# A decoder's first attention with keys as weights, and its expert choice by channel

### What does this kernel compute?

```python
# layer 0 attention: 32 heads of 8 channels, causal, with ALiBi of one slope
scores = jnp.einsum('bhqd,bhkd->bhqk', q, k) / jnp.sqrt(8.)
scores = jnp.where(causal, scores, -10000.) + alibi * m
out = jnp.einsum('bhqk,bhkd->bhqd', softmax(scores), v) @ W_proj + b_proj
...
# layer 0 cross attention: 8 heads of 32 channels/tokens, keys and values are ctx
...
# layer 1 FFN: base product and the 2 best of 8 experts of rank 16
base = jnp.einsum('btd,od->bto', x, weight)
logits = jnp.einsum('btd,ed->bte', x, router_w)
topk_vals, topk_idx = jax.lax.top_k(softmax(logits), 2)
w_dense = scatter(topk_vals / topk_vals.sum(-1), topk_idx)
Ax = jnp.einsum('nd,erd->ner', x_flat, lora_A)
out = base + jnp.einsum('ner,ne,eor->no', Ax, w_dense, lora_B) * 2.
```

### Which lines change?

- Layer 0 attention, P stages: the keys (`ks`, unmasked) are the weights and masked queries (`qt` times the head mask, written to `kz` by GpSimd) move, four matmuls of 512 columns in place of sixteen of 128. GpSimd's stages l0_k become l0_qz.
- Layer 0, S stages: four matmuls of 512 columns in place of eight of 256; the same for the S stages of the cross attention.
- In the S and P stages of the layer 0 attention the mask is the first thing that is written to the banks (`start=True`), and the waits for queries and keys stand behind it.
- Layer 1 FFN: the logits get 14 columns of their own (6 of them zeros, stage m_a). A new stage m_g makes the rank activations by channel and the logits once more. The choice is max, sum of the two best times a factor, match_replace and a comparison on VectorE; ScalarE takes tanh of all 8 logits against the mean of the two best. The factors, spread over 16 ranks each, are transposed, and VectorE multiplies them with the rank activations behind the transpose.
- l1_qkv is split in l1_qk and l1_vv, c_qg in c_q and c_gt (the gate, now after the value products), and the statistics behind l1_o and c_o are stages of their own.
- All five lists and the banks of the stages are new. TensorE's list asks for 26 matmuls of zeros where it asked for 41, and GpSimd widens batch 1's context (`own.1`) behind the four l0_qz. The lists of ScalarE and VectorE, and the middle of TensorE's, are left out below.

```diff
 PE_ORDER = """
-l0_qk0.0:01*9 l0_qk1.0:23 l0_S0.0:46 l0_vv.1:0 l0_qk0.1:13 l0_qk1.1:45 l0_mx0.0:6 l0_vv.0:7 l0_S1.0:02 l0_P0.0:64 l0_mx1.0:2*4 l0_P1.0:06 l0_S0.1:24
-l0_V0a.0:0 l0_V0b.0 l0_S1.1:46 l0_V1a.0 l0_V1b.0 l0_mx0.1:1 bias.0:2 l0_P0.1:40 l0_o.0:3 l0_mx1.1:2*1 l0_P1.1:64 x0_S0.0:20 l0_V0a.1:6 l0_V0b.1
...
-c_S0.0:62 c_xT.1:0 c_f.0:1 c_f.1:4*1 c_qg.1:01 c_S0.1:26 c_mx.0:4 c_P0.0:04 c_mx.1:2*2 c_P0.1:06 c_V0a.0:3 c_V0b.0 c_V0a.1:2*3 c_V0b.1 c_o.0:3*1
-c_o.1:6*3 m_xT.0:7 m_a.0:2*3 m_xT.1:3 m_a.1:7*1 m_x.0:6*1 m_b.0:3*1 m_x.1:2*2 m_o.0 m_b.1:3 m_o.1
+l0_qk0.0:01*7 l0_S0.0:24*1 l0_qk1.0:06 l0_qk0.1:17 l0_qk1.1:23 l0_S1.0:40 l0_mx0.0:6 l0_vv.1:7 l0_vv.0:6 l0_S0.1:42 l0_P0.0:60 bias.0:4 l0_mx1.0:5
+l0_P1.0:62 l0_S1.1:40 l0_V0a.0:6 l0_V0b.0 l0_V1a.0 l0_V1b.0 l0_mx0.1:7*1 l0_P0.1:02 l0_o.0:7*1 l0_mx1.1:6 l0_P1.1:42 x0_S0.0:60 l0_V0a.1:4 l0_V0b.1
...
+l1_o.1:1 c_q.0:2 c_f.0:3 c_xT.1:0 c_S0.0:64 c_f.1:1*1 c_q.1:0*1 c_gt.1:3 c_S0.1:64 c_mx.0:1 c_P0.0:20 c_mx.1:4*3 c_P0.1:62 c_V0a.0:5 c_V0b.0
+c_V0a.1:4 c_V0b.1 c_gt.0:5*1 c_o.0:2*1 c_o.1:3 m_xT.0:2*1 m_a.0:4*2 m_g.0:5 m_xT.1:2 m_x.0:3 m_a.1:6 m_g.1:2 m_b.0:7 m_x.1:5 m_b.1:4 m_o.0 m_o.1
 """
...
 POOL_ORDER = """
-own.0 l0_k0.0 own.1 l0_k1.0 l0_k0.1 l0_k1.1 xb0.0 xb0.1 l0_ln.0 l0_ln.1 w_n0.0 x0_ln.0 x0_ln.1 f_ln.0 f_ln.1 xb1.0 xb1.1 w_n1.0 c_rms.0 l1_ln.0
-c_rms.1 l1_ln.1 c_ln.0 c_ln.1 m_ln.0 m_ln.1
+own.0 l0_qz0.1 l0_qz0.0 l0_qz1.0 xb0.0 xb0.1 l0_qz1.1 own.1 l0_ln.0 l0_ln.1 x0_ln.0 w_n0.0 x0_ln.1 f_ln.0 f_ln.1 xb1.1 w_n1.0 xb1.0 c_rms.0 c_rms.1
+l1_ln.1 l1_ln.0 c_ln.0 c_ln.1 m_ln.0 m_ln.1
 """
 SP_ORDER = """
-x_qk.0 x_qk.1 t_s.0 w_v.0 load_r.0 t_k.0 w_p.0 load_r.1 w_dn.0 w_gu0.0 load_m.0 w_o1.0 w_kvc.0 w_gu1.0 w_m.0 w_qv1.0 w_qgc.0 w_decay.0 load_m.1 out.0
+x_qk.0 t_s.0 x_qk.1 load_r.0 t_k.0 w_v.0 load_r.1 w_p.0 w_dn.0 w_gu0.0 load_m.0 w_o1.0 w_kvc.0 w_gu1.0 w_m.0 load_m.1 w_qv1.0 w_qgc.0 w_decay.0 out.0
 out.1
 """
...
+        def by_rank(tile):
+
+            return tile.rearrange("p (e r) -> p e r", e=E)
+
+        def spread(of_expert):
+
+            return of_expert.unsqueeze(2).broadcast_to([128, E, R])
...
-                    nc.gpsimd.tensor_scalar(st[w.u][:, 17:18], st[w.u][:, 12:13], 0.5, None, ALU.mult).then_inc(half_factor_ready[w.u], 1)
+                    nc.gpsimd.tensor_scalar(st[w.u][:, 17:18], st[w.u][:, 12:13], -0.5, None, ALU.mult).then_inc(half_factor_ready[w.u], 1)
...
-                elif stage in ("l0_k0", "l0_k1"):
+                elif stage in ("l0_qz0", "l0_qz1"):
                     k = int(stage[-1])
 
-                    wait_freed(pool, w, f"l0_qk{k}", 1)
-                    nc.gpsimd.tensor_tensor(kz[u][:, 4 * k:4 * k + 4, :], ks[u][:, k, :].unsqueeze(1).broadcast_to([128, 4, 128]),
-                                            head8.unsqueeze(2).broadcast_to([128, 4, 128]), ALU.mult).then_inc(kz_ready[u], 1)
+                    wait_freed(pool, w, f"l0_qk{k}")
+                    nc.gpsimd.tensor_tensor(kz[u][:, 4 * k:4 * k + 4, :], qt[u][:, k, :].unsqueeze(1).broadcast_to([128, 4, 128]),
+                                            head8.unsqueeze(2).broadcast_to([128, 4, 128]), ALU.mult).then_inc(qz_ready[u], 1)
...
                 elif stage == "m_a":
 
+                    slot = wait_full(act, w, "m_g")
+                    wait_use(act, w, rstd_ready, NORM_USE["c"])
                     wait_use(act, w, gap_ready, 1)
-                    wait_use(act, w, half_factor_ready, 2)
-                    nc.scalar.activation(st[u][:, 20:22], st[u][:, 18:20], ACT.Tanh, scale=st[u][:, 17:18]).then_inc(half_gap_ready[u], 1)
-                elif stage == "m_b":
+                    nc.scalar.activation(st[u][:, 42:50], at_bank(slot)[:, 128:128 + E], ACT.Tanh, bias=st[u][:, 18:19], scale=st[u][:, 12:13])\
+                      .then_inc(bank_free[slot], 1)
+                elif stage == "m_g":
 
                     slot = wait_full(act, w, stage)
-                    nc.scalar.activation(gb[u][:, 128:256], at_bank(slot)[:, 0:128], ACT.Copy).then_inc(bank_free[slot], 1)
+                    nc.scalar.activation(gb[u][:, 0:128], at_bank(slot)[:, 0:128], ACT.Copy).then_inc(ranks_ready[u], 1)
...
                 elif stage == "m_a":
 
                     s = wait_full(dve, w, "m_a")
-                    logits = at_bank(s)[:, E * R:E * R + E]
+                    logits = at_bank(s)[:, PAD:PAD + E]
                     link(nc.vector.max(st[u][:, 24:32], logits))
-                    nc.vector.tensor_tensor(st[u][:, 18:20], st[u][:, 24:26], st[u][:, 25:23:-1], ALU.subtract).then_inc(gap_ready[u], 1)
-                    link(nc.vector.max_index(ix[u][:, :], st[u][:, 24:32], logits))
-                    link(nc.vector.tensor_copy(st[u][:, 32:34], ix[u][:, 0:2]))
-                    link(nc.vector.tensor_tensor(st[u][:, 40:56].rearrange("p (i e) -> p i e", i=2), iota8.unsqueeze(1).broadcast_to([128, 2, E]),
-                                                 st[u][:, 32:34].unsqueeze(2).broadcast_to([128, 2, E]), ALU.is_equal))
+                    wait_use(dve, w, half_factor_ready, 2)
+                    nc.vector.scalar_tensor_tensor(st[u][:, 18:19], st[u][:, 24:25], st[u][:, 25:26], st[u][:, 17:18], ALU.add, ALU.mult).then_inc(gap_ready[u], 1)
+
+                    link(nc.vector.memset(st[u][:, 26:32], 0.0))
+                    link_freed(nc.vector.match_replace(st[u][:, 64:64 + PAD + E], st[u][:, 24:32], at_bank(s)[:, 0:PAD + E], TAKEN), w, "m_a")
+                    nc.vector.tensor_scalar(st[u][:, 34:42], st[u][:, 64 + PAD:64 + PAD + E], TAKEN, None, ALU.is_equal).then_inc(chosen_ready[u], 1)
+                elif stage == "m_t":
+
+                    wait_freed(dve, w, "m_g")
+                    wait_use(dve, w, chosen_ready, 1)
+                    nc.vector.scalar_tensor_tensor(by_rank(wx[u][:, :]), spread(st[u][:, 42:50]), 1.0, spread(st[u][:, 34:42]), ALU.add, ALU.mult)\
+                      .then_inc(spread_ready[u], 1)
                 elif stage == "m_b":
 
-                    s = place(w, "m_a")
-                    wait_use(dve, w, half_gap_ready, 1)
-                    chosen = st[u][:, 40:56].rearrange("p (i e) -> p i e", i=2)
-                    link(nc.vector.scalar_tensor_tensor(chosen, st[u][:, 20:22].unsqueeze(2).broadcast_to([128, 2, E]), 1.0, chosen, ALU.add, ALU.mult))
-                    link(nc.vector.tensor_tensor(st[u][:, 56:64], st[u][:, 40:48], st[u][:, 48:56], ALU.add))
-                    nc.vector.tensor_tensor(gb[u][:, 0:128].rearrange("p (e r) -> p e r", e=E),
-                                            at_bank(s)[:, 0:E * R].rearrange("p (e r) -> p e r", e=E),
-                                            st[u][:, 56:64].unsqueeze(2).broadcast_to([128, E, R]), ALU.mult).then_inc(bank_free[s], 1)
+                    wait_use(dve, w, ranks_ready, 1)
+                    s = wait_full(dve, w, "m_b")
+                    nc.vector.tensor_tensor(gb[u][:, 128:256], at_bank(s)[:, 0:128], gb[u][:, 0:128], ALU.mult).then_inc(bank_free[s], 1)
...
-            def add_mask(slots, mask, full):
+            def begin_with_mask(slots, mask):
 
                 for rows in range(4):
                     for g in range(4):
-                        ins = nc.tensor.matmul(bank(slots, g)[32 * rows:32 * rows + 32, :], group(identb, g)[:, 32 * g:32 * g + 32],
-                                               group(mask, g)[:, rows, :].unsqueeze(1).broadcast_to([32, 4, 128]),
-                                               start=False, stop=True, skip_group_check=True)
-                        if full and rows == 3 and g % 2:
-                            ins.then_inc(bank_full[slots[g // 2]], 1)
+                        nc.tensor.matmul(bank(slots, g)[32 * rows:32 * rows + 32, :], group(identb, g)[:, 32 * g:32 * g + 32],
+                                         group(mask, g)[:, rows, :].unsqueeze(1).broadcast_to([32, 4, 128]),
+                                         start=True, stop=False, skip_group_check=True)
 
             def flat(keys, g, first, n):
                 return group(keys, g)[:, first:first + n, :].rearrange("p i n -> p (i n)")
@@ -878,20 +894,22 @@
             def queries0(w, stage):
 
                 k, slots, u = int(stage[-1]), quad(w, stage), w.u
-                for i in (0, 2):
-                    for g in range(4):
-                        nc.tensor.matmul(bank(slots, g)[:, 128 * i:128 * i + D], group(qb[u], g)[:, k, :], flat(kzb[u], g, 4 * k + i, 2),
-                                         start=(i == 0), stop=False, skip_group_check=True)
-                add_mask(slots, alibi_qk, True)
+                begin_with_mask(slots, alibi_qk)
+                wait_use(pe, w, qb_ready, 1 + k)
+                wait_use(pe, w, kb_ready, 1 + k)
+                for g in range(4):
+                    ins = nc.tensor.matmul(bank(slots, g), group(qb[u], g)[:, k, :], flat(kzb[u], g, 4 * k, 4), start=False, stop=True, skip_group_check=True)
+                    if g % 2:
```

(93 more changed lines are left out.)

55 lines of the change are left out of this document (25 added, 30 removed).

### Where does the old version spend its time?

The page is one execution under the profiler, slowest core; times in us unless marked ns, Lnnn a source line. Parts: engine busy times, 40 slices in busy tenths (PEclk is TensorE's granted clock), DMA queues, the critical chain, the costliest instruction groups (busy, mean ns, idle before and its releaser), DMA issues.

```text
span 114.5 us, 3497 instructions; the slowest of 8 cores (112.4 to 114.5 us)
## 1 busy us (share of the span) xinstructions
PE 101.3 (88%) x1479; PEld 74.2 (65%) x1479; DVE 76.8 (67%) x155; ACT 45.2 (40%) x97; POOL 30.5 (27%) x70
## 2 busy tenths in 40 slices
PE   6989966999979989989999998999999978999920
PEld 2569524557657657766989986987676657555710
DVE  0079563498489779960896587667845890998581
ACT  5055461831770882396008531212125438302200
POOL 8915689004200020430010001740056000006030
PEclk9999998599999999999999999999999999999999
DMA  3999715427356365173000000000000000000002
GB/s 93 260 246 301 267 41 167 119 115 268 53 216 185 87 243 112 77 246 135 0 0 6 0 0 0 3 6 0 0 0 6 0 0 6 0 0 0 6 0 92
DMA packets 3041, 9.61 MB, mean 84 GB/s; under 512 B 593, under 2 KB 1106, under 8 KB 2898
## 3 DMA queue, kind: packets, MB, share of 16 engines
q1 hardware_dynamic: 3026, 9.38, 26.4%
HBM read 9.12 MB, written 0.26 MB: 82 GB/s over the span
## 4 chain that ended last, share of the span: by engine, by line
PE 67%; POOL 7%; DMA 6%; DVE 6%; ACT 4%; issue 4%; SPq 1%; POOLq 1%; ACTq 0%; DVEq 0%
PE psum L853 14%; PE psum L1147 9%; PE psum L846 7%; PE psum L990 7%; DMA xr<-in_xr 6%; PE psum L935 4%; PE psum L1008 3%; POOL own L444 3%; PE psum L833 3%; PE psum L892 3%; PE psum L919 3%; ACT pb L487 3%; POOL kz L455 2%; PE psum L869 2%; PE psum L839 2%
## 5 line engine op out<-in xcount | busy, mean ns | idle before, releaser
L634 DVE TENSOR_REDUCE nh<-psum 128x8 bf16<-128x1024 f32 (+1 forms) x20 | 23.6, 1213 | 6.5 <-PE psum L869 4.5
L402 POOL TENSOR_TENSOR st<-st,start 128x1 f32<-128x1 f32 x14 | 8.2, 587 | 53.0 <-DVE st L642 52.7
L833 PE MATMUL psum<-zeros 128*128 128x512 bf16 x41 | 13.7, 436 | 1.0 <-DVE zeros L597 1.0
L487 ACT ACTIVATE pb<-psum,start 128x1024 f32<-128x1024 f32 x8 | 8.6, 1111 | 7.7 <-PE psum L898 7.7
L1147 PE MATMUL psum<-xt,w_gu 128*128 128x128 f32 x88 | 10.4, 277 | 0.3 <-ACT xt L475 0.3
L1147 PEld LDWEIGHTS psum<-xt,w_gu 128*128 128x128 f32 x88 | 10.0, 192 | 0.8 <-ACT xt L475 0.6
L475 ACT ACTIVATE xt<-psum 128x256 f32<-128x256 f32 x8 | 3.1, 384 | 17.7 <-PE psum L839 17.7
L668 DVE STREAM_TRANSPOSE kz<-psum 128x512 f32<-128x512 f32 x6 | 4.2, 706 | 6.2 <-PE psum L1008 3.4
L487 ACT ACTIVATE pb<-psum 128x1024 f32<-128x1024 f32 x8 | 7.8, 1025 | 0.5 <-PE psum L924 0.4
L990 PE MATMUL psum<-pb,v 128*32 128x128 f32 x192 | 6.9, 288 | 0.8 <-ACT pb L487 0.8
L833 PEld LDWEIGHTS psum<-zeros 128*128 128x128 bf16 x41 | 3.8, 107 | 5.1 <-issue 2.9
(11 more groups left out here) (157 smaller groups left out, 201.0 us busy)
## 6 DMA issues: line engine op xcount, KB each, us to landing
w_gu<-in_w_gu SPq DMA_DIRECT2D x2, 704.0 KB, 4.5
decay<-in_w_decay SPq DMA_DIRECT2D x1, 1024.0 KB, 6.0
dn<-in_w_dn SPq DMA_DIRECT2D x1, 896.0 KB, 11.6
qv<-in_w_qv SPq DMA_DIRECT2D x1, 896.0 KB, 5.6
start<-in_start SPq DMA_DIRECT2D x2, 416.0 KB, 4.4
xr<-in_xr SPq DMA_DIRECT2D x2, 384.0 KB, 8.7
kvo<-in_w_kvc SPq DMA_DIRECT2D x1, 768.0 KB, 4.9
wm<-in_w_m SPq DMA_DIRECT2D x1, 520.0 KB, 4.2
```

The lines of the kernel that those rows point to most:

```text
L402: nc.gpsimd.tensor_tensor(st[w.u][:, factor:factor + 1], st[w.u][:, held:held + 1], minus_half, ALU.pow).then_inc(rstd_ready[w.u], 1)
L487: nc.scalar.activation(pb[:, p, :], at_bank(s), ACT.Exp, bias=bias, scale=scale).then_inc(bank_free[s], 1)
L634: nc.vector.tensor_reduce(dst, at_bank(s).rearrange(dims, **kw), AX.X, ALU.max, negate=True).then_inc(bank_free[s], 1)
L833: nc.tensor.matmul(at_bank(first)[:, 0:512], zeros, zeros.unsqueeze(1).broadcast_to([128, 4, 128]), start=True, stop=True, skip_group_chec ...
```

### How long did it take before?

| | |
|---|---|
| time, median of 3 runs | 117.85 us (116.43 to 117.95) |
| profiled execution, its own time | 116.41 us |
| profiled execution, span of the slowest core (core 6) | 114.5 us; the 8 cores 112.4 to 114.5 us |
| TensorE (PE) busy | 101.3 us, 88% of the span, 1479 matmuls |
| VectorE (DVE) busy | 76.8 us, 67% |
| ScalarE (ACT), GpSimd (POOL) busy | 45.2 us, 40%; 30.5 us, 27% |
| chain of waits, share of the span | PE 67%, POOL 7%, DMA 6%, DVE 6%, ACT 4% |
| matmuls of zeros | 41, busy 13.7 us |
| granted TensorE clock (PEclk), slices 1 to 12 of 40 | 9 9 9 9 9 9 8 5 9 9 9 9, and 9 in all later ones |

### What was expected?

The prediction took TensorE to set the end (busy 88% of the span, 67% of the chain). Its terms summed to 5.3 us, counted as 4.0 from 117.85 us: 113.8 us, 8 in 10 between 111.3 and 116.8.

### Faster or slower?

Faster: a run takes 3.5% less time than it did.

The kernel takes 113.3 us (median of 4 executions, 112.31 to 113.93) against 117.48 us before (median of 4, 116.43 to 117.95): 0.9648 of the time, with a 95% interval of 0.9546 to 0.975. Over the whole study the kernel before had a median of 117.16 us in 31 executions.

A forecast was written before the change was run, and what follows sets the result against it.

The forecast's parts named there:

- Order of layer 0: First attention: most of TensorE's 1.93 us wait for GpSimd's masked keys goes; 2.2 us saved for wait and clock together.
- Wide products: Layer-0 attentions: matmuls of 512 columns shorten four key stages by 0.9 us and eight score stages by 0.9 us.
- Masks ahead: Layer-0 attention: masks that open the banks fill waits, saving 0.2 us.
- End: Last FFN: fewer choice steps and a freer second-batch transpose, against about 0.5 us added TensorE work a batch; net 0.6 us.
- Fewer fillers: TensorE's list: 26 filling matmuls (of zeros) in place of 41 give 0.5 us.
- Waits for VectorE: Whole kernel: some of the 5.3 us sum turns into waits for VectorE, so only 4.0 us is counted.

### Why was the prediction right, and which of its steps were wrong?

The forecast was 113.8 us, and 113.3 us were measured. The total was right, but several terms missed and offset each other, which was luck.

**Main cause.** TensorE's program of the first attentions has 128 matmul records fewer, and that is worth most of the gain: the wide products alone, with masks and order as before, took 114.57 us against 117.16. The columns that pass, and so the products' times, are the same (1.07 us for 1.10, 0.33 for 0.33). What went away are stops of TensorE of 0.2 to 2.1 us, with operands ready and no wait in the trace, behind its 675th and 923rd record of matmuls and loads. A program on 8 cores is as slow as the unluckiest: with the wide products alone the least core stayed at 112 us, and the slowest went from 115.2 to 112.7. Cutting the products in the kernel after to their old number of records brought stops back behind record 675 on three cores, and 114.0 us. That is only 0.7 us more than after, with ranges that overlap, so under the new order the records are worth less than the 2.6 us of the kernel before. In the one traced execution of the kernel before the stops were small (0.48 and 0.18 us), and its slowest core was held by the wait for GpSimd and the clock; but with that wait taken away the slowest core was still at 114.7 us, and in the traced execution the two longest cores, 114.8 and 114.5 us, had stops of 1.4 and 0.9 us at these records.

With the records of waits and signals counted as well, the places are 699 and 955, 256 apart, and a third, 1467, is 512 further on (stops of 1.09, 0.82 and 0.29 us there in two kernels). The profile's queue for instructions has 12 packets for the programs with 1464 to 1480 matmuls and 11 for the shorter ones, each of 16,384 bytes. The Trainium skill, in "Advanced Engine Details and Errata", section ISA Cache, says that a line of the instruction cache holds 16 KB or 256 instructions, and in "Runtime: NRT & Kernel Launch", section Terms, that the instruction memory is refilled in blocks of 16 KiB; packets and distance agree.

By their times these stops are waits for such a packet, though the trace names no releaser. All 27 stops of 0.17 us or more at these places, 0.17 to 2.14 us long, end 1.26 to 1.59 us after the end of a packet, and at none of the 840 places 256 records apart (443, 699 and so on), in the traces of all 8 cores of ten kernels, does TensorE start sooner than 1.26 us after the end of its packet. In the longest stop the packet started 6.4 us after TensorE passed the place before, took 0.94 us, and TensorE went on 1.47 us after it. The wide products help because fewer instructions are used in the same time: the 256 records up to place 699 lasted 4.0 to 5.1 us (without the stops) in the five long programs, and 6.6 to 7.4 us in the five short ones, which came to places 699 and 955 at least 2.49 us after the end of their packet. For the next 256 records the lengths lie closer (5.0 to 7.0 and 7.1 to 7.4 us); there the packet also started earlier in the short programs, at most 3.7 us behind place 699 where it was up to 6.4 us in the long ones. Why a packet starts late on one core and not on the next stays open: behind places 187 to 1211 it started 0.2 to 6.4 us after TensorE passed them. While the packet of the longest stop was outstanding, the DMA engines were busy for 0.49 of the time, so they were not full.

**Order of layer 0: right in kind.** The prediction gave 2.2 us for a wait of 1.93 us for GpSimd and a low clock behind it. The wait is gone. It read the low clock from the key product behind the wait, 1.20 us for 1.10, but the clock was still 0.93 there; it fell at 19.1 us, for 3.4 us, and its cost was behind that product. Two stretches of the kernel before on core 6 (length; busy time of TensorE, its weight loads, VectorE, ScalarE and GpSimd; clock, DMA share, GB/s):

```profile
18.12:19.32 1.20, 1.20 (x48) 1.06 (x48) 0.18 (x1) 0.00 (x0) 1.20 (x2) 0.93 0.84 207
19.10:22.50 3.40, 3.21 (x80) 1.65 (x77) 0.90 (x1) 2.02 (x3) 1.10 (x2) 0.51 0.51 169
```

Above all, the wait was read from the slowest core, where others waited 0 to 0.9 us, and moving the context's widening behind GpSimd's expansions alone gave 0.6% (116.65 us). The whole order of layer 0 is worth more: with the old one in the kernel after, 114.65 us, so 1.35 us. The expansions and second score products stand further ahead in the lists, and the stretch from the first key product to the cross attention's values fell from 25.77 to 24.00 us; 0.5 us go back at the start, since more work stands ahead of the first key product.

**Wide products: 1.8 us by the wrong step.** The prediction gave 1.8 us to products that it took to become shorter. It priced four products of 512 columns at 0.87 us, from a run of equal matmuls in which none was first, and a score product at 0.22 us, from a product of 512 columns that directly followed another. In the kernel after they took 1.07 and 0.33 us, for 1.10 and 0.33 before. That step should have given 0.1 us (4 times 0.03). What the wide products gave, 2.6 us in the kernel before, came by something else, the number of instructions.

**Masks ahead, 0.2 us: no more than that.** The prediction let the masks, written first, fill waits. On top of the wide products they took the time from 114.57 to 114.68 us, no difference, although the stretch to the cross attention's values fell by 0.74 us at the median core (26.47 to 25.73). Alone they gave nothing (117.83 us), and the stops came on every core of the traced execution.

**End, 0.6 us saved: wrong in sign.** The prediction took the shorter choice of experts, its freer transpose and about 0.5 us of added TensorE work a batch to save 0.6 us in the last FFN. But the new products of ranks and logits are 0.69 and 0.51 us a batch, TensorE multiplies with the logits' weights twice, and the second batch's input transpose waits behind the first batch's new products. The stretch from the last output projection to the end became 13.59 us from 12.98. With the old choice and its 8 fillers put back it was 13.12 us and the kernel took 112.99 us, so the new choice costs 0.3 to 0.5 us even against more fillers.

**Fewer fillers, 0.5 us: no gain in time.** With 26 matmuls of zeros instead of 41 in the kernel before it took 117.29 us. In both layers' attentions and the first FFN they had filled gaps; the last stretch became 0.7 us shorter. That this did not reach the time fits the stops of 1.25 and 1.09 us on the slowest core of its trace, but was not tested.

**Waits for VectorE, 1.3 us taken off the sum: right in kind.** Between 12 and 54 us TensorE waited for VectorE for 0.3 to 0.7 us on the cores of the kernel before and for 1.1 to 1.5 us on those of the kernel after. What this costs in time was not measured by itself.

**Not in the sum.** Layer 1's split stages and order shortened its attentions from 30.05 to 29.18 us on every core. Which of the moved stages does this wasn't tried.

### What carries over to other kernels?

Look at idle time that the profile gives to "issue" in the middle of equal instructions, on all cores and not on the slowest alone, and count the records ahead of it, those that only wait or signal too: if the number is the same in each core, or two such numbers are a multiple of 256 apart as here, look at the packets of the instruction queue ahead of the stop. If the supply of instructions is behind it, fewer, wider instructions help even where they pass the same columns (here 2.6 us). Compare the least and the slowest core of each kernel: what lowers only the slowest is a gain that no term taken from one core's critical path holds. Price a matmul group from a row where it stands in the same surroundings, as the first behind another kind, and not from the middle of a uniform run.

### What was not expected of the hardware?

- A stop of 2.14 us, followed by a wait of 0.97 us for ScalarE, had a second price: the granted clock was 0.56 over the 3.3 us behind both, and the value products took 3.31 us for 1.96.
- TensorE stood for instructions in the middle of equal products, and went on 1.26 to 1.59 us after the end of a packet of 16,384 bytes in all 27 stops.
- The kernel after has its own slow core for another cause. On core 6 TensorE waited 1.1 us for the second load of projection weights, and from 8.40 to 13.10 us its clock was 0.64; the 24 records of projections took 4.54 us where core 3, at clock 1.00, took 2.92. It ended at 111.8 us, core 3 at 110.6.
- Four matmuls of 512 columns and sixteen of 128 in four row groups took the same time to 3% (1.07 and 1.10 us).
